# Attention and ternary feed-forward on one core: rounding inside tanh, half of the mean subtractions on ScalarE, token work in single steps

### What does this kernel compute?

```python
x = x + xattn(layernorm(x), ctx)    # q = x Wq^T; k, v = split(ctx Wkv^T); softmax over 64 keys,
                                    # lower-triangular mask; out = (probs v) Wout^T
x = x + ffn(layernorm(x))

def act_quant(x):                   # per row
    scale = 127.0 / clip(max(abs(x)), 0.0001, None)
    return clip(round(x * scale), -128, 127) / scale
def ternary_quant(w):
    s = mean(abs(w))
    return round(tanh(w / (s + 1e-8))) * arctanh(s)
def linear_bit(x, w, g):
    return act_quant(rmsnorm(x, g)) @ ternary_quant(w).T
def ffn(x):
    return linear_bit(silu(linear_bit(x, w1, g1)) * linear_bit(x, w2, g2), w3, g3)
```

### Which lines change?

- tanh writes int16, which rounds it, into three buffers that lie in tiles not yet in use (q_h, hT_raw, sq_junk); GpSimd then issues three DMAs that convert them to the bf16 weights. VectorE's rounding goes.
- The mean of batches 0, 1, 4 and 5 is subtracted on ScalarE, with the sign turned; VectorE turns the sign of the others too, and the copy of the transposed tokens turns it back.
- The two exponentials of a batch follow one another. Half sums and row sums are signalled and taken for each half of a batch.
- The arctanh series is cut into pieces inside later iterations. The token work of batches 5, 6 and 7 is done in single steps in feed-forward slots 1 to 9, three slots for a batch, with a second buffer for u in the space of xT.
- TensorE's order is changed within the iterations and where the two parts meet.

```diff
-        tanh_ready, tern_ready = sem("tanh_ready"), sem("tern_ready")
-
-        AHEAD = 6
+        tanh_ready = sem("tanh_ready")
+        tern_ready = [sem(f"tern{i}_ready") for i in (1, 2, 3)]
+
+        FIRST = 5
+        ON_ACT = (0, 1, 4, 5)
+        ON_DVE = tuple(b for b in range(B) if b not in ON_ACT)
...
-        def late(b):
-
-            return isinstance(b, int) and AHEAD <= b < B
+        def tokens_of(T):
+
+            return FIRST + (T - 1) // 3, (T - 1) % 3
...
+        def u_of(b):
+
+            return u_other if b >= FIRST and (b - FIRST) % 2 == 0 else u
+
+        def u_before(b):
+
+            return b - 1 if b < FIRST else None if b == FIRST else b - 2
...
+        tern = (q_h[:].rearrange("p t n -> p (t n)"), hT_raw[:].rearrange("p t n k -> p (t n k)"),
+                sq_junk[:].rearrange("p t n -> p (t n)").bitcast(i16))
+        u_other = xT[:].rearrange("p b c s -> p (b c s)")[:, 0:TB * 2 * D].rearrange("p (t w d) -> p t w d", t=TB, w=2)
...
-            return max(b + 1, 4)
+            return 4 if b < 4 else 6 if b < 6 else 8
...
+                def series(terms):
+
+                    for n in terms:
+                        if n == 11:
+                            step(g.tensor_scalar(poly, sq, 2.0 / 13, 2.0 / 11, ALU.mult, ALU.add))
+                            continue
                         step(g.tensor_tensor(out=poly, in0=poly, in1=sq, op=ALU.mult))
                         step(g.tensor_scalar(poly, poly, 2.0 / n, None, ALU.add))
-                    step(g.tensor_tensor(out=poly, in0=poly, in1=w_s[:], op=ALU.mult))
+                        if n == 1:
+                            step(g.tensor_tensor(out=poly, in0=poly, in1=w_s[:], op=ALU.mult))
+
+                def ternary(i):
+
+                    need(pool, tanh_ready, i + 1)
+                    g.dma_start(wT[:, i * WN:(i + 1) * WN], tern[i]).then_inc(tern_ready[i], 16)
...
+                def scaled_tile(b, t):
+                    if b in ON_ACT:
+                        need(pool, xc_act, ON_ACT.index(b) + 1)
+                    else:
+                        need(pool, xc_dve, ON_DVE.index(b) + 1)
+                    if u_before(b) is not None:
+                        need(pool, qx_ready, 2 * u_before(b) + t + 1)
+                    g.tensor_tensor(out=u_of(b)[:, t, :, :], in0=xc[:, t, :].unsqueeze(1).to_broadcast([P, 2, D]),
+                                    in1=g12[:], op=ALU.mult).then_inc(u_ready, 1)
+
                 def scaled(b):
-                    need(pool, xc_ready, b + 1)
-                    need(pool, qx_ready, 2 * b)
                     for t in range(TB):
-                        last = g.tensor_tensor(out=u[:, t, :, :],
-                                               in0=xc[:, t, :].unsqueeze(1).to_broadcast([P, 2, D]),
-                                               in1=g12[:], op=ALU.mult)
-                    last.then_inc(u_ready, 1)
+                        scaled_tile(b, t)
...
+                    if 0 <= j - 4 < 3:
+                        ternary(j - 4)
                     if from_(j, 2):
                         scaled(j - 2)
+                    if j == 2:
+                        series((11, 9, 7, 5))
+                    if j == 3:
+                        series((3, 1))
+                    if j == 4:
+                        log_branch()
...
+                    a, step_ = tokens_of(T)
                     if live_tile(T) and not last_tile(T):
                         gained(T, t)
-                    if t == 0 and late(b + AHEAD):
-                        factor(b + AHEAD)
-                        scaled(b + AHEAD)
                     if live_tile(T):
                         scales(T, t, b)
-                    if t == 1 and late(b + AHEAD):
-                        token_scale(b + AHEAD)
+                    if T > 0 and a < B:
+                        if step_ < 2:
+                            scaled_tile(a, step_)
+                        else:
+                            if a > FIRST:
+                                factor(a)
+                            token_scale(a)
...
-                arctanh_terms()
-                iteration(2)
-                iteration(3)
-                log_branch()
-                for j in range(4, B - 1):
+                log_inputs()
+                for j in range(2, B - 1):
                     iteration(j)
                 token_scale(4)
                 values(7)
                 factor(5)
-                scaled(5)
-                token_scale(5)
...
+                    if from_(j, 1):
+                        project(j - 1)
                     if from_(j, 3):
                         need(pe, rT_ready, j)
                         tokens_T(j - 3, bank5)
-                    if from_(j, 1):
-                        project(j - 1)
                     probs_T(j, 1)
...
+                    if live(j + 2):
+                        mask(j + 2)
                     if j == 1:
                         weight_sum()
+                    recip_T(j)
...
-                pe.wait_ge(tern_ready, 3)
+                for i in range(3):
+                    pe.wait_ge(tern_ready[i], 16)
...
-                    if t == 0 and late(b + AHEAD - 1) and b > 0:
-                        tokens_T(b + AHEAD - 1, hT_banks[b % 2])
-
-
+                    a, step_ = tokens_of(T)
+                    if step_ == 1 and a - 1 < B:
+                        tokens_T(a - 1, hT_banks[a % 2])
+
+
+                probs_T(7, 0)
                 need(pe, shifted, 2 * B)
                 up(0, 0, 0, 0)
-                up(0, 0, 0, 1)
-                probs_T(7, 0)
                 project(6)
                 probs_T(7, 1)
-                up(1, 1, 0, 0)
+                up(0, 0, 0, 1)
                 weigh(7)
                 recip_T(7)
-                tokens_T(4, bank7)
-                slot(0, 0, 0)
+                up(1, 1, 0, 0)
+                up(1, 1, 0, 1)
                 project(7)
-                tokens_T(5, bank7)
-                need(pe, bank4_free, B)
+                up(2, 0, 1, 0)
                 schedule(slot)
...
-                    a.activation(w_in[:, bass.ds(i * WN, WN)], w_in[:, bass.ds(i * WN, WN)], ACT.Tanh,
+                    a.activation(tern[i], w_in[:, bass.ds(i * WN, WN)], ACT.Tanh,
                                  scale=w_inv[:, bass.ds(i, 1)]).then_inc(tanh_ready, 1)
...
                     need(act, xT_done, b + 1)
                     n = TB * 2 * DC * P
                     a.activation(xqT[:].rearrange("p t n k -> p (t n k)")[:, bass.ds(b * n, n)], bank_[:].bitcast(i16),
-                                 ACT.Identity, bias=round_c[:, 1:2]).then_inc(xqT_ready, 1)
+                                 ACT.Identity, scale=-1.0, bias=round_c[:, 2:3]).then_inc(xqT_ready, 1)
+
+                def centre(b):
+
+                    need(act, b_stats, b + 1)
+                    need(act, u_ready, 2 * b)
+                    for t in range(TB):
+                        last = a.activation(xc[:, t, :], x_sb[:, tile_cols(b, t)], ACT.Identity, scale=-1.0,
+                                            bias=fb_mv[:, t, 0:1])
+                    last.then_inc(xc_act, 1)
                 def iteration(j):
                     if from_(j, 2):
                         recip_T_copy(j - 1)
+                    if j < 5:
+                        weight_tanh(j - 2)
                     if from_(j, 3):
                         quantise(j - 3)
                     recip_widen(j)
                     probs_T_copy(j, 0)
                     if from_(j, 3):
                         tokens_T_copy(j - 3, bank5)
-                    if live(j + 1):
-                        exponentials(j + 1, 0)
+                    exponentials(j + 1, 0)
+                    exponentials(j + 1, 1)
+                    query_copy(j + 2)
                     probs_T_copy(j, 1)
-                    if live(j + 1):
-                        exponentials(j + 1, 1)
-                    if live(j + 2):
-                        query_copy(j + 2)
+                    if j - 1 in ON_ACT:
+                        centre(j - 1)
                 weight_sums(0)
                 probs_T_copy(0, 0)
...
                 probs_T_copy(0, 1)
                 act.wait_ge(rstd_done, 2)
                 exponentials(1, 0)
+                exponentials(1, 1)
                 query_copy(2)
-                exponentials(1, 1)
                 recip_T_copy(0)
                 weight_sums(1)
                 recip_widen(1)
                 probs_T_copy(1, 0)
                 weight_sums(2)
                 exponentials(2, 0)
-                probs_T_copy(1, 1)
                 exponentials(2, 1)
                 query_copy(3)
+                probs_T_copy(1, 1)
+                centre(0)
                 recip_T_copy(1)
+                act.wait_ge(ln_in, 1)
+                a.activation(w_ln[:], w_ln[:], ACT.Ln).then_inc(ln_out, 1)
+                recip_widen(2)
```

(166 more changed lines are left out.)

### Where does the old version spend its time?

The page is one execution under the profiler, slowest core; times in us unless marked ns, Lnnn a source line. Parts: engine busy times, 40 slices in busy tenths (PEclk is TensorE's granted clock), DMA queues, the critical chain, the costliest instruction groups (busy, mean ns, idle before and its releaser), DMA issues.

```text
span 200.6 us, 3287 instructions
## 1 busy us (share of the span) xinstructions
PE 148.5 (74%) x1082; PEld 97.3 (49%) x1082; DVE 164.4 (82%) x309; ACT 142.9 (71%) x195; POOL 130.0 (65%) x212
## 2 busy tenths in 40 slices
PE   5979886888779499697789764284888778775380
PEld 5567655676566377475557341131353243332360
DVE  1179799999788947999959598985989999999950
ACT  2026978985699586895769976696799998896220
POOL 4063727279885883877625669879878988997100
PEclk9999999999969958999699998557699999999588
DMA  5999920000000000000000000220234635534311
GB/s 167 320 379 423 400 117 0 7 0 0 3 2 0 3 0 0 3 0 0 0 3 2 0 0 0 52 52 5 52 80 88 149 82 115 120 78 100 83 54 54
DMA packets 20944, 15.02 MB, mean 75 GB/s; under 512 B 15296, under 2 KB 19648, under 8 KB 20416
## 3 DMA queue, kind: packets, MB, share of 16 engines
q1 hardware_dynamic: 20704, 14.42, 24.9%
q10 hardware_dynamic: 224, 0.39, 0.6%
HBM read 9.04 MB, written 2.10 MB: 56 GB/s over the span
## 4 chain that ended last, share of the span: by engine, by line
DVE 41%; POOL 15%; ACT 14%; PE 14%; issue 12%; DMA 2%; DVEq 0%; POOLq 0%; ACTq 0%
DVE c_max L1160 7%; DVE hh L1136 7%; ACT q_x L812 5%; ACT probs L769 4%; POOL u L434 4%; DVE u_max L1041 4%; PE bank L580 3%; POOL half_sum L404 3%; DVE hT L1147 3%; DVE row_max L962 3%; DVE y L1187 3%; DVE row_sum L975 2%; ACT probsT L754 2%; PE wide L587 2%; DMA out<-y 2%
## 5 line engine op out<-in xcount | busy, mean ns | idle before, releaser
L685 PE MATMUL wide<-wT,xqT 128*128 128x512 bf16 x128 | 36.0, 428 | 7.9 <-DVE hh L1136 6.7
L456 POOL TENSOR_TENSOR c_h<-hh,g3b 128x1024 f32<-128x1024 f32 x15 | 35.4, 2361 | 3.4 <-DVE hh L1136 3.3
L404 POOL TENSOR_TENSOR half_sum<-probs 128x512 f32<-128x512 f32 x16 | 20.3, 1270 | 24.9 <-ACT probs L769 24.9
L685 PEld LDWEIGHTS wide<-wT,xqT 128*128 128x128 bf16 x128 | 12.7, 107 | 25.8 <-issue 9.5
L705 PE MATMUL bank<-wT,hT 128*128 128x256 bf16 x112 | 15.9, 289 | 10.4 <-DVE hT L1147 10.4
L580 PE MATMUL bank<-woutT,attnT 128*128 128x256 f32 x64 | 20.0, 466 | 4.2 <-DVE attnT L983 4.2
L885 ACT ACTIVATE sq_junk<-hh,root_x 128x1024 bf16<-128x1024 f32 x16 | 18.3, 1147 | 5.3 <-DVE hh L1136 4.6
L769 ACT ACTIVATE probs<-probs,ln_rstd 128x1024 f32<-128x1024 f32 x16 | 18.4, 1152 | 4.9 <-DVE probs L968 4.8
L812 ACT ACTIVATE q_x<-u,round_c,qs_x 128x256 f32<-128x256 f32 x32 | 16.6, 588 | 7.1 <-issue 3.6
L434 POOL TENSOR_TENSOR u<-xc,g 128x512 f32<-128x512 f32 x16 | 20.0, 1272 | 2.4 <-ACT q_x L812 2.4
L968 DVE TENSOR_TENSOR probs<-wide,row_max 128x1024 f32<-128x1024 f32 x16 | 19.3, 1217 | 1.7 <-PE bank L506 1.6
(11 more groups left out here) (122 smaller groups left out, 303.3 us busy)
## 6 DMA issues: line engine op xcount, KB each, us to landing
out<-y SPq DMA_DIRECT2D x16, 128.0 KB, 2.0
x_sb<-in_x SPq DMA_DIRECT2D x1, 1280.0 KB, 10.3
xT<-in_xT SPq DMA_DIRECT2D x1, 1280.0 KB, 17.5
w_in<-in_w1T SPq DMA_DIRECT2D x1, 1024.0 KB, 12.3
w_in<-in_w2T SPq DMA_DIRECT2D x1, 1024.0 KB, 11.4
w_in<-in_w3T SPq DMA_DIRECT2D x1, 1024.0 KB, 13.5
x_sb<-in_x SPq DMA_DIRECT2D x1, 512.0 KB, 6.4
xT<-in_xT SPq DMA_DIRECT2D x1, 512.0 KB, 7.2
```

The source lines that it names most:

```text
L404: last = g.tensor_tensor(out=half_sum[:, t, :, :], in0=e[:, :, 0, :], in1=e[:, :, 1, :], op=ALU.add)
L456: g.tensor_tensor(out=c_h[:, t, :], in0=hh[:, t, :], in1=g3b[:], op=ALU.mult).then_inc(c_ready, 1)
L685: last = nc.tensor.matmul(wide[:, (w * 2 + n) * 512:(w * 2 + n + 1) * 512], xqT_cols(T, w * DC + c), w_cols[:, c, n * 512:(n + 1) * 512], ...
```

### How long did it take before?

| | |
|---|---|
| median of 3 runs | 201.26 us (200.65 to 203.17) |
| the profiled execution's own time | 202.36 us |
| its span in the profile | 200.6 us |
| busy: VectorE, TensorE, ScalarE, GpSimd | 164.4, 148.5, 142.9, 130.0 us |
| largest shares of the chain that ended last | VectorE 41%, GpSimd 15%, ScalarE 14%, TensorE 14% |

### What was predicted before the run?

VectorE was taken to set the pace from about 30 to 184 us: 201.3 - 8.5 (its work) + 2 (back through ScalarE) - 4 (waits) + 1 (new waits) = 191.8, rounded to 192 us; range 187 to 199 in 8 of 10 cases.

### Faster or slower?

The kernel now needs 5.1% less time.

The changed kernel takes 190.44 us (median of 4 runs, 189.76 to 192.64); the kernel before, run beside it, 201.2 us. The ratio is 0.9486, with a 95% interval of 0.9423 to 0.9548. The ratios are taken over fast executions alone, without those over 1.5% above the fastest of their kernel, while the medians hold all of them. The profiled execution of the kernel before had itself taken 202.36 us, that of the changed kernel 190.22, so the two traces lie further apart (200.6 and 188.1 us) than the medians.

What follows compares the result with a forecast made beforehand.

Steps and rivals of the forecast that it cites:

- The step that failed in its form: VectorE, mostly on the path: 3.6 us of weight rounding plus 4.9 us of mean subtractions removed, 8.5 us, less 2 us.
- 2 us that come back through ScalarE: Attention part: ScalarE gains an estimated 5 us from the eight mean passes, so perhaps 2 us of the gain returns.
- the means' 4.9 us: VectorE: eight of sixteen mean subtractions removed, 8 x 0.607 = 4.9 us.
- The terms for VectorE's work: VectorE: three weight roundings, 3.6 us, and eight mean subtractions, 4.9 us, removed; 8.5 us together.
- The step on the waits: VectorE's waits for projection, scaled tokens and row bound: 4 us go, about 1 us of new ones arise.
- The step on the tiles: Feed-forward tiles 1 to 9: token work lifts GpSimd from 3.4 to about 5 us a tile, close to VectorE's load.
- The strongest danger named: Casting DMAs issued late hold TensorE's first up-projection; with saturated ScalarE and GpSimd, about 206 us; slower by over 2%: 0.04.

### Why the forecast of 192 us held, and which of its steps did not

The forecast was 192 us (187 to 199) from 201.3; measured were 190.4 us.

**The main cause** is that VectorE has less to do in the attention part. With both moves undone, the rounding of the weights and all sixteen mean subtractions back on VectorE, the changed kernel took 197.8 us: 7.3 of its gain of 10.8 us were gone. Three of the four runs lay at 197.7 to 198.0 us and one at 194.3, so on that one about 4 us. The trace puts the gain in the same place: from 40 us to the first gate product of the feed-forward part VectorE was busy 61.3 of 71.1 us in the kernel before, 54.4 of 61.2 in the changed kernel, and 61.4 of 69.0 with both moves undone.

**The step that failed in its form** was to add the two moves up, 3.6 us for the rounding and 4.9 us for the means, less 2 us that come back through ScalarE. With only the rounding back the kernel took 192.3 us (1.8 more), with only the means back 191.4 (0.9 more), with both 197.8 (7.3 more), so 4.6 us belong to neither alone (3.6 us, if the fastest run of each kernel is taken). The term that was worth least is the means' 4.9 us. With only the means back on VectorE, the stretch from 40 us to the first gate product was as long as in the changed kernel (61.1 and 61.2 us): VectorE was busy 3.0 us more and ScalarE 3.2 us less. In the changed kernel ScalarE was busy 56.0 us of that stretch, more than VectorE, and 8.97 of the last 9 us before the first gate product. The reading that fits these totals is that, once the rounding is gone, what the means take off VectorE is lost again on ScalarE. With both moves undone VectorE's work grew by 6.9 us and the stretch by 7.8. In the kernel before, the rounding alone moved gave 4.7 us; the interval, 2.8 to 6.1, does not tell this from its own 3.6.

**TensorE's clock** had no term in the forecast. It differs between the traces: from 67 to 101 us the granted clock was 0.85 in the kernel before and a projection matmul took 547 ns on average, and 1.00 and 386 ns with the rounding alone moved. With both moves undone one projection of eight matmuls took 3.19 us, at a granted clock of 0.81 from 92 to 101 us, against 1.99 us at 1.00 in the changed kernel, and it stands in the chain that ended last. But how much of the gain it makes is not shown, as executions of one kernel differ in it too. With the rounding alone moved, the traced execution took 194.1 us at a mean clock of 0.955, and the other three 195.9 to 196.5 us at 0.910 to 0.930, about as in the kernel before, 0.906 to 0.923. And with both moves undone the clock was 0.88 between 29 and 43 us, which cost 1.5 us against the kernel with only the means back, before the first tanh (at 47.3 and 45.8 us); up to there the two kernels execute the same instructions. So these 1.5 us of that trace come from neither move.

**The terms for VectorE's work were set too high.** Of 8.5 us, 6.0 are gone over the whole span. The forecast took 0.607 us for a mean subtraction, the average of all sixteen, 4.9 us for eight. The eight that were moved, in four pairs, took 4.0 us in the kernel before (start, us, what):

```profile
40.84 1.04 DVE L1035 TENSOR_SCALAR xc<-x_sb,fb_mv 128x256 f32<-128x256 f32 x2
...
52.61 1.36 DVE L1035 TENSOR_SCALAR xc<-x_sb,fb_mv 128x256 f32<-128x256 f32 x2
...
91.66 0.99 DVE L1035 TENSOR_SCALAR xc<-x_sb,fb_mv 128x256 f32<-128x256 f32 x2
...
107.70 0.62 DVE L1035 TENSOR_SCALAR xc<-x_sb,fb_mv 128x256 f32<-128x256 f32 x2
```

The dearest pair, 2.63 us, is of a batch that stayed on VectorE. ScalarE paid 3.6 us for its eight, not 5.

**The step on the waits, 4 us less and 1 us of new ones, came near in its sum and was wrong in its parts.** All waits of VectorE of 0.5 us or more in total add up to 14.8 us before and 10.9 us after. The arctanh series did not hold anything up: put back in one block, the kernel took 189.4 us. The token work spread over nine tiles gained almost nothing where it was spread: the 15 steps from tile 0 to tile 15 take 71.9 us and took 72.6. VectorE's waits for GpSimd's row bound (3.4 us) and scaled tokens (2.3 us of the 3.7 lay in that stretch) are gone, but 4.4 us of new ones, for the gate of ScalarE and the up-projection, stand at its start and in it, and VectorE's work, 65 of 72 us, sets the length either way. The waits for the projection went from 3.8 to 0.5 us; with the old order of instructions in the attention iterations they were 3.8 us again, and the first gate product came no later (100.97 against 101.23 us). So a wait was taken for time, and that the sum came out is in part luck: from 40 us to the first gate product, 6.9 us less work and 3.0 us less idle time of VectorE stand for the 8.5 less 2 and the 4 less 1 of the forecast.

**The step on the tiles was near in time and too high in load.** The forecast said that GpSimd and VectorE would both need about 5 us a tile while tokens are made. The nine steps from the gate product of tile 0 to that of tile 9 took 43.4 us, 4.8 a tile, but in them VectorE was busy 38.1 us and GpSimd 37.5, each 4.2 a tile. The last two steps, without tokens, took 3.9 us each.

**The strongest danger named, late casting DMAs, did not come.** GpSimd spent 0.6 to 0.8 us on each, they landed in 3.1 us, and the last was there about 4.6 us ahead of the first up-projection.

**The new order** of exponentials, projection and shifts is worth about 1 us (191.4 us with it undone), which is within the scatter of the runs. What is left of the gain when both moves are undone, 200.4 to 197.8 us, was not taken apart: spread token work, half sums and TensorE's order where the parts meet were not tried by themselves.

### What carries over to other kernels?

Do not add up two reliefs of one engine: undo them singly and together, since the first may take most of what both can give. When half of a relief is done by handing work to a second engine, look at that engine's load over the whole stretch, not in one window: here it became the busier of the two. Before two traces are compared, see how far each lies from the median of its kernel, and how the granted clock differs between executions of the same kernel. When work is moved to a later part that the same engine bounds, expect the part to keep its length however the waits in it are renamed.

### What was not expected of the hardware?

VectorE's casts of int16 to bf16 and its mean subtractions, when started inside one of GpSimd's long multiplications (128x1024, 2.4 us), end only just after it. The timeline of the changed kernel (start, us, what), VectorE:

```profile
149.28 0.42 DVE L1186 CAST hT<-hT_raw 128x1024 bf16<-128x1024 int16 x1
...
152.89 2.29 DVE L1186 CAST hT<-hT_raw 128x1024 bf16<-128x1024 int16 x1
```

and GpSimd:

```profile
152.52 2.38 POOL L495 TENSOR_TENSOR c_h<-hh,g3b 128x1024 f32<-128x1024 f32 x1
```

The cast takes 0.42 us at 149.28 us, where GpSimd runs only operations on one element per partition (one of them from 149.44 to 150.10). The one that started at 152.89 us, inside the operation that ran until 154.90, ended at 155.18. One that started at 119.07 us, inside 117.65 to 120.00, ended at 120.29. A pair of mean subtractions of the kernel before took 2.63 us from 117.56 us on in the same way, under GpSimd's operation from 117.41 to 119.78 us, against 0.62 us at 107.70. The gate products on VectorE keep their 1.21 to 1.22 us beside GpSimd. The Trainium skill, "Advanced Engine Details and Errata", section "VectorE Performance Modes", says that VectorE's second SBUF port is shared with GpSimd, so that GpSimd instructions and VectorE's two-port ones block each other; the trace agrees on VectorE's side, with 2.29 against 0.42 us for a cast and 2.63 against 0.62 us for a pair of subtractions.
